# Expert blocks of 128 slots in place of 256, scatter-adds in turn into two buffers, weights loaded where the expert changes, padding rows not gathered

## The chip, the cores and the metric

The kernel runs on one core of a Trainium2 chip. The metric is the time of one execution on the device, in microseconds (us). Engines go by these names: PE is TensorE (matrix products), DVE is VectorE, ACT is ScalarE, POOL is GpSimd, SP is SyncE, which here only issues DMAs.

## What is computed

The input is 4 batches of 512 tokens with 512 channels. Four residual stages follow one another: a selective scan over a context, a feed-forward with ternary weights, an attention with two groups of keys, and a mixture of experts. The change touches the last one:

```python
scores = jax.nn.sigmoid(x @ gate_w)
topk_w, topk_i = jax.lax.top_k(scores, TOP_K)
topk_w = topk_w / (jnp.sum(topk_w, axis=-1, keepdims=True) + 1e-20)
combine = jnp.sum(jax.nn.one_hot(topk_i, N_EXP, dtype=topk_w.dtype) * topk_w[..., None], axis=1)
g = jnp.einsum('td,edf->tef', x, wg)
u = jnp.einsum('td,edf->tef', x, wu)
act = jax.nn.silu(g) * u
routed = jnp.einsum('tef,efd,te->td', act, wd, combine)
```

There are 2048 tokens, 32 experts with 192 hidden channels, and 6 experts for each token, so 12288 pairs of a token and an expert. A shared expert is added for all tokens. All of it is float32.

## The kernel before

Everything up to the routing is dense work that the change leaves alone, except for two clears and a few small steps beside it. What matters is the last stage.

**Preparation.** ACT normalizes the tokens (L659) and SP stores them to the DRAM table `Hd` (L394), in two buffers of one batch each, so that the third batch's normalization waits for the first one's stores. Ahead of these stores SP issues the shared expert's weights (L384, L385) and two stores of zeros (L387, L388), which fill the rows behind the 2048 real ones in `Hd` and in `out`. DVE has cleared the source of the zeros (L1319). Then PE and ACT compute the gate, and DVE picks the six experts and computes for each pair a slot number. Each expert's slots begin at a multiple of `BLK`. POOL scatters token number and weight of each pair into the list `listd` (L476, 96 indirect DMAs), which comes back as the table `meta` (L414). The list was filled before with padding rows: they point behind the real tokens and have weight 0. In the meantime PE computes the shared expert, and SP stores its sum with the residual to `out`. DVE also computes for each block which expert it belongs to (`expert_i`, L1404 to L1407).

**The loop over blocks.** There are `NBLK` = 79 blocks of `BLK` = 256 slots, enough for any routing; blocks behind the last used slot are padding and go to the last expert. Each block takes these steps; u is the buffer, s mod 2:

- SP loads the expert's up-weights `wgu` (gate and up side by side, 768 KB, L407) when the split of the block before last has ended, then the down-weights `wdn` (384 KB, L409), likewise. Before each pair of loads it reads the expert's number into a register (L405).
- POOL copies the block's token numbers out of `meta` (L490), waits for its own copy, and issues two gathers of 128 rows of 2 KB from `Hd` into `G` (L494).
- PE turns the rows (L970), ACT and DVE copy them out of PSUM as a high and a low part (L709, L1420). The weights are split in the same way (L702 and L1428 for `wgu`, L693 and L1448 for `wdn`), in every block. A product is then three matmuls, high by high, high by low, low by high (L977).
- PE computes gate and up, ACT the silu (L689), DVE the product (L1443). PE turns that (L997), ACT and DVE split it (L684, L1433), and PE multiplies by the down-weights.
- DVE and ACT scale the two halves of 128 rows by the pairs' weights into `Yb` (L1457, L717).
- POOL copies the token numbers again (L506) and issues two indirect DMAs that add the rows of `Yb` onto `out` in DRAM (L512).

The engines meet only by semaphores. The order on each engine is written out by hand: PE turns the activations of block s-1, then does up of s, turns the tokens of s+1, then down of s-1 (`block_pe`). ACT and DVE follow that order (`block_act`, `block_dve`) with the split of the down-weights in the middle of the turn, between the two halves of the silu. POOL alternates between the gather for s+1 and the adds for s-2 (`block_dmas`). The adds for a block wait until all adds before it have landed, since two of them may hit the same token:

```python
ge(pool, added, 32 * s)
pool.tensor_copy(aidx[:, :, 0], meta[:, ds2(s), 0]).then_inc(aidx_ready, 1)
```

`steps` runs a step function over all blocks: a few written out, the middle in a hardware loop of two blocks, the rest written out.

## Time and profile before

| what | us |
| --- | --- |
| median of 3 runs | 2853.95 |
| lowest and highest run | 2853.08, 2890.66 |
| span of the profiled execution | 2874.6 |
| first up-projection of a block starts at | 2038.24 |
| last one starts at | 2844.98 |

The profile is of one execution, and the page gives its span alone as its time. The span runs from the first instruction to the last. In the views, "idle" is the time in which an engine had nothing to run, with the event that ended it; the time of a DMA from issue to landing is the time from the start of its instruction to the last byte. An engine's instruction can overlap with the next by some 0.1 us, so durations in a row may add up to slightly more than the distance of the starts. On POOL an indirect DMA's row is the work of describing its rows, and the transfer itself follows.

### The profile page before, as it was taken

The page shows a single profiled execution, that of the slowest core. Times are in us where ns is not written, and L with a number is a line of the kernel's source. Part 1 is how long each engine was busy: PE and PEld are TensorE (multiplying, and loading weights), DVE is VectorE, ACT ScalarE, POOL GpSimd, SP SyncE. Part 2 cuts the span into 40 slices and gives each one's busy share as a digit, 9 for nine tenths or more (in the row PEclk, how much of TensorE's full clock was granted, in tenths as well). Part 3 has the DMA queues.
Part 4 walks back from the last instruction along what each step waited for, and adds up shares of the span by engine and source line. Part 5 has one row for each costly group of instructions (what it writes and reads, how often), then busy time and mean ns, then how long its engine had stood idle before and what let it go on. Part 6 is the DMA issues. An engine that isn't in the chain of part 4 may idle for free.

```text
span 2874.6 us, 30068 instructions
## 1 busy us (share of the span) xinstructions
PE 2335.7 (81%) x8735; PEld 1380.7 (48%) x8740; DVE 1790.1 (62%) x2159; ACT 1118.5 (39%) x2355; POOL 1005.1 (35%) x790
## 2 busy tenths in 40 slices
PE   3668998567999576999665999897688889888886
PEld 1223443223444233444222444643587778787775
DVE  7994564995464897465699456351465556565553
ACT  3332552432453432454332345200354445454443
POOL 1440120350121252021053022047566556655554
PEclk7788898688899677899688899899799999999998
DMA  4000000000000000000000000202588789887876
GB/s 164 0 0 0 8 1 1 0 0 1 8 1 2 0 0 1 10 1 1 1 0 0 0 1 1 106 30 63 148 238 206 204 217 241 210 212 206 209 199 130
DMA packets 68942, 202.94 MB, mean 71 GB/s; under 512 B 11697, under 2 KB 12209, under 8 KB 68194
## 3 DMA queue, kind: packets, MB, share of 16 engines
q0 software_dynamic: 38464, 82.96, 14.3%
q1 hardware_dynamic: 30370, 118.69, 12.0%
q8 instruction: 49, 0.80, 0.1%
q14 instruction: 59, 0.48, 0.1%
HBM read 150.50 MB, written 51.12 MB: 70 GB/s over the span
## 4 chain that ended last, share of the span: by engine, by line
PE 39%; DVE 20%; issue 16%; DMA 15%; POOL 7%; ACT 2%; POOLq 1%; DVEq 0%; ACTq 0%; SPq 0%
DVE arena L1162 14%; DMA out<-region,aidx 12%; PE ps L857 9%; PE ps L880 8%; PE ps L869 5%; POOL listd L476 3%; POOL out L512 3%; DMA region<-Hd,gidx 3%; PE ps L897 2%; PE ps L822 2%; PE ps L800 2%; PE ps L977 1%; PE ps L834 1%; PE ps L828 1%; PE ps L808 1%
## 5 line engine op out<-in xcount | busy, mean ns | idle before, releaser
L782 PE MATMUL ps<-arena,ident 128*128 128x512 f32 x512 | 330.0, 803 | 174.6 <-POOL arena L463 141.9
L463 POOL TENSOR_TENSOR arena<-arena,Cr 128x2048 f32<-128x2048 f32 (+1 forms) x64 | 276.8, 4325 | 527.2 <-DVE arena L1162 527.2
L469 POOL TENSOR_TENSOR arena<-arena,prob_scale 128x496 f32<-128x496 f32 x128 | 129.6, 1012 | 834.5 <-DVE prob_scale L1262 834.5
L1162 DVE TENSOR_TENSOR_SCAN arena<-arena 128x2048 f32<-128x2048 f32 x64 | 407.8, 6372 | 0.0
L977 PE MATMUL ps<-wgup,GTp 128*128 128x384 f32 x1896 | 353.8, 341 | 4.2 <-DVE GTp L1420 4.2
L977 PEld LDWEIGHTS ps<-wgup,GTp 128*128 128x128 f32 x1896 | 330.5, 190 | 4.8 <-DVE GTp L1420 4.8
L512 POOL DMA_INDIRECT out<-region,aidx x158 | 284.1, 1798 | 112.7 <-POOL aidx L506 58.2
L1256 DVE TENSOR_REDUCE nm<-ps 128x2 f32<-128x992 f32 x128 | 152.5, 1191 | 250.4 <-PE ps L857 250.4
L782 PEld LDWEIGHTS ps<-arena,ident 128*128 128x128 f32 x512 | 124.8, 257 | 354.7 <-POOL arena L463 173.0
L857 PE MATMUL ps<-arena 32*128 32x512 f32 x512 | 267.2, 673 | 12.7 <-ACT arena L637 12.7
L977 PE MATMUL ps<-wdnp,aTp 96*128 96x512 f32 x948 | 266.3, 435 | 1.6 <-DVE aTp L1433 1.6
L880 PE MATMUL ps<-arena 128*32 128x256 f32 x1024 | 247.7, 390 | 0.0
L970 PE MATMUL ps<-ident,region 128*128 128x128 f32 x632 | 99.4, 308 | 144.6 <-DMA region<-Hd,gidx 144.4
L977 PEld LDWEIGHTS ps<-wdnp,aTp 96*128 96x128 f32 x948 | 195.1, 213 | 42.1 <-DVE aTp L1433 1.9
L1420 DVE TENSOR_TENSOR GTp<-ps,GTp 128x1024 fp32r<-128x1024 f32 x79 | 96.8, 1225 | 173.6 <-ACT GTp L709 173.6
L647 ACT ACTIVATE arena<-ps 128x512 f32<-128x512 f32 x128 | 76.4, 597 | 311.2 <-PE ps L869 311.2
L494 POOL DMA_INDIRECT region<-Hd,gidx x158 | 160.1, 1013 | 96.4 <-POOL gidx L490 65.0
L1428 DVE TENSOR_TENSOR wgup<-region,wgup 128x1536 fp32r<-128x1536 f32 x79 | 139.0, 1759 | 80.0 <-ACT wgup L702 51.9
L635 ACT ACTIVATE arena<-ps,nm 128x496 f32<-128x496 f32 x256 | 172.8, 675 | 11.7 <-DVE nm L1257 11.7
L578 ACT ACTIVATE Cr<-ps 128x512 f32<-128x512 f32 x64 | 38.1, 596 | 346.2 <-PE ps L757 346.2
L570 ACT ACTIVATE arena<-arena,negA 128x511 f32<-128x511 f32 x256 | 162.9, 709 | 10.1 <-DVE arena L1162 6.4
L869 PEld LDWEIGHTS ps<-ident,arena 128*128 128x128 f32 x1024 | 115.3, 146 | 100.8 <-issue 98.6
(234 smaller groups left out, 3653.2 us busy)
## 6 DMA issues: line engine op xcount, KB each, us to landing
region<-in_w_gu SPq DMA_DIRECT2D x79, 768.0 KB, 6.1
region<-in_w_dn SPq DMA_DIRECT2D x79, 384.0 KB, 4.3
Hd<-arena SPq DMA_DIRECT2D x16, 256.0 KB, 5.9
out<-X SPq DMA_DIRECT2D x16, 256.0 KB, 2.0
X<-in_x SPq DMA_DIRECT2D x1, 3072.0 KB
region<-Hd,gidx POOLq DMA_INDIRECT x158, 5.2
out<-region,aidx POOLq DMA_INDIRECT x158, 6.1
ctx<-in_ctxT SPq DMA_DIRECT2D x4, 512.0 KB, 3.5
```

The source lines that it names most:

```text
L463: pool.tensor_tensor(hs[n % 3][:, e:], hs[n % 3][:, e:], Cr[:, n % 2, :].unsqueeze(1).to_broadcast([P, KT - e, L]), ALU.mult).then_inc(hc_ ...
L494: pool.indirect_dma_start(G[:, u, q], None, Hd, bass.IndirectOffsetOnAxis(gidx[:, u, q, 0:1].bitcast(U32), 0))\
L512: pool.indirect_dma_start(out, bass.IndirectOffsetOnAxis(aidx[:, q, 0:1].bitcast(U32), 0), Yb[:, u, q], None, compute_op=ALU.add).then_inc ...
L570: i = act.activation(dA[n % 2][:, e, 1:L], delta[:, e, 1:L], ACT.Exp, scale=negA[:, e * DS + n:e * DS + n + 1])
L635: act.activation(Pr[:, s, q, 0:MAIN], ps[:, bank, 0:MAIN], ACT.Exp, bias=nm[:, s, q:q + 1], accum_out=esum[:, s, q:q + 1])
L782: i = pe.matmul(ps[:, e, :], ident[:, :], hs[n % 3][:, e], start=(n == 0), stop=(n == DS - 1))
L857: i = pe.matmul(ps[:, 2 * (it % 2) + q, :], qk[rows, tile, t * P:(t + 1) * P], qk[rows, KT + tile, :], start=True, stop=True)
L869: i = pe.transpose(ps[:, 4 + q, j * P:(j + 1) * P], Pr[:, it % 2, q, j * P:(j + 1) * P], ident[:, :])
L880: i = pe.matmul(ps[rows, 6 + tile // 2, (tile % 2) * 2 * P:(tile % 2 + 1) * 2 * P], Vn[:, j, h * HD:(h + 1) * HD], PT[:, it % 2, :, j * P: ...
L977: ins = pe.matmul(out, a(pa), w(pw), start=(first and i == 0), stop=(last and i == 2))
L1162: dve.tensor_tensor_scan(flat(hs[n % 3]), flat(dA[n % 2]), flat(dBu[n % 2]), 0.0, ALU.mult, ALU.add).then_inc(scan_done.sem, 1)
L1256: dve.tensor_reduce(nm[:, s, 0:2], ps[:, 2 * s:2 * s + 2, 0:MAIN], AX.X, ALU.max, negate=True)
```

## The change

- A block has 128 slots, and there are 127 blocks. Each gathers once, has one up- and one down-product, and adds once. `G` and `Yb` have four buffers, the turned tokens and activations two. `steps` now loops over four blocks at a time.
- Blocks of even number add to `out`, those of odd number to a new DRAM buffer `out2` (2176 rows). An add waits only for the adds to the same buffer. `out2` is cleared by one more DMA on SP, from an SBUF tile of zeros, behind the two smaller stores of zeros and ahead of those of `Hd`. At the end POOL issues one DMA that adds `out2` onto `out`.
- SP reads a second register, `fresh_i`, for each block: 1 if the expert differs from that of the block two before, which used the same weight buffer. Both weight loads depend on it. The split of the weights runs in every block as before. The first two blocks' loads now stand behind the load of `meta`.
- The gather has a bounds check that leaves out rows behind the last token. `G` is cleared once by DVE, so that a row left out holds finite numbers.
- POOL gathers for s+2 in place of s+1. All scaling is ACT's. The split of the down-weights moves to the end of the turn, behind the turned tokens of s+1.

```diff
-BLK = 256
-NBLK = 79
+BLK = 128
+NBLK = 127
...
-    G = carve(5120, 2, 2, DM)
-    Yb = carve(9216, 2, 2, DM)
+    G = carve(5120, 4, DM)
+    Yb = carve(7168, 4, DM)
...
+    AT_BANK = (4, 7)
+    GTp = two_parts("GTp", P, 2, KT, BLK)
...
+    aTp = two_parts("aTp", FH, 2, 2, BLK)
...
+    out2 = nc.dram_tensor("out2", [NT * P + BLK, DM], F32, kind="Internal").ap()
...
+    added = [sem(f"added{c}") for c in range(2)]
+    merged, g_zeroed = sem("merged"), sem("g_zeroed")
...
+        for s in range(8):
+            step(s, s // 4, s % 4)
+        with eng.Fori(2, last) as r:
+            for u in range(4):
+                step(4 * r + u, r, u)
+        for s in range(4 * last, NBLK):
+            step(s, s // 4, s % 4)
...
-            sp.dma_start(Hd[NT * P:NT * P + BLK, :].rearrange("(a p) d -> p a d", p=P), zero_rows).then_inc(zeros_stored, 16)
-            sp.dma_start(out[NT * P:NT * P + BLK, :].rearrange("(a p) d -> p a d", p=P), zero_rows).then_inc(zeros_stored, 16)
+            sp.dma_start(Hd[NT * P:NT * P + BLK, :], zero_rows).then_inc(zeros_stored, 16)
+            sp.dma_start(out[NT * P:NT * P + BLK, :], zero_rows).then_inc(zeros_stored, 16)
+            sp.dma_start(out2.rearrange("(t p) d -> p t d", p=P), zero_rows.unsqueeze(1).to_broadcast([P, NT + 1, DM]))\
+                .then_inc(zeros_stored, 16)
...
+                fresh = sp.value_load(fresh_i[0:1, ds1(s)], min_val=0, max_val=1)
                 ge(sp, wgu_lo, s - 1)
-                sp.dma_start(wgu[:, u], w_gu[e]).then_inc(wgu_loaded[u], 16)
+                sp.dma_start(wgu[:, u % 2], w_gu[e], cond=fresh).then_inc(wgu_loaded[u % 2], 16)
                 ge(sp, wdn_lo, s - 1)
-                sp.dma_start(wdn[0:FH, u], w_dn[e]).then_inc(wdn_loaded[u], 16)
-
-            for s in range(2):
-                load_weights(s, 0, s)
+                sp.dma_start(wdn[0:FH, u % 2], w_dn[e], cond=fresh).then_inc(wdn_loaded[u % 2], 16)
+
             sp.wait_ge(scattered, 16 * NT * TOPK)
             sp.dma_start(meta[:, :, :], listd.rearrange("(p n) c -> p n c", p=P)).then_inc(meta_loaded, 16)
-            steps(sp, load_weights, 2, NBLK - 1)
-            sp.wait_ge(added, 16 * 2 * NBLK)
+            steps(sp, load_weights)
+            sp.wait_ge(merged, 16)
...
-            def gather(s, u, r):
-                ge(pool, gt_ready, s - 1)
-                ge(pool, gathered[u], 32 * r)
-                pool.tensor_copy(gidx[:, u, :, 0], meta[:, ds2(s), 0]).then_inc(gidx_ready, 1)
+            def gather(s, r, u):
+                if no_block(s):
+                    return
+                ge(pool, gathered[u], 16 * r)
+                pool.tensor_copy(gidx[:, u:u + 1], meta[:, ds1(s), 0]).then_inc(gidx_ready, 1)
+                ge(pool, gt_ready, s - 3)
                 pool.wait_ge(gidx_ready, s + 1)
                 settle()
-                for q in range(2):
-                    pool.indirect_dma_start(G[:, u, q], None, Hd, bass.IndirectOffsetOnAxis(gidx[:, u, q, 0:1].bitcast(U32), 0))\
-                        .then_inc(gathered[u], 16)
+                pool.indirect_dma_start(G[:, u], None, Hd[0:NT * P, :],
+                                        bass.IndirectOffsetOnAxis(gidx[:, u:u + 1].bitcast(U32), 0),
+                                        bounds_check=NT * P - 1, oob_is_err=False).then_inc(gathered[u], 16)
+
+            def add(s, r, u):
+                if no_block(s):
+                    return
+                ge(pool, added[u % 2], 16 * half(r, u))
+                pool.tensor_copy(aidx[:, u:u + 1], meta[:, ds1(s), 0]).then_inc(aidx_ready, 1)
+                pool.wait_ge(aidx_ready, s + 1)
+                pool.wait_ge(y_done, s + 1)
+                settle()
+                pool.indirect_dma_start((out, out2)[u % 2], bass.IndirectOffsetOnAxis(aidx[:, u:u + 1].bitcast(U32), 0), Yb[:, u], None,
+                                        compute_op=ALU.add).then_inc(added[u % 2], 16)
 
             def block_dmas(s, r, u):
-                if not isinstance(s, int) or 1 < s + 1 < NBLK:
-                    gather(s + 1, 1 - u, r if u == 0 else r + 1)
-                if not isinstance(s, int) or s >= 2:
-                    add(s - 2, u)
-
-            def add(s, u):
-
-                ge(pool, added, 32 * s)
-                pool.tensor_copy(aidx[:, :, 0], meta[:, ds2(s), 0]).then_inc(aidx_ready, 1)
-                pool.wait_ge(aidx_ready, s + 1)
-                pool.wait_ge(y_d, s + 1)
-                pool.wait_ge(y_a, s + 1)
-                settle()
-                for q in range(2):
-                    pool.indirect_dma_start(out, bass.IndirectOffsetOnAxis(aidx[:, q, 0:1].bitcast(U32), 0), Yb[:, u, q], None,
-                                            compute_op=ALU.add).then_inc(added, 16)
+                gather(s + 2, r + (u + 2) // 4, (u + 2) % 4)
+                add(s - 2, r if u >= 2 else r - 1, (u + 2) % 4)
 
             gather(0, 0, 0)
-            gather(1, 1, 0)
+            gather(1, 0, 1)
             pool.wait_ge(out_stored, 16 * NT)
-            steps(pool, block_dmas, 0, NBLK - 1)
+            steps(pool, block_dmas)
             for s in range(NBLK - 2, NBLK):
-                add(s, s % 2)
+                add(s, s // 4, s % 4)
+            pool.wait_ge(added[0], 16 * ((NBLK + 1) // 2))
+            pool.wait_ge(added[1], 16 * (NBLK // 2))
+            pool.dma_start(out[0:NT * P, :], out2[0:NT * P, :], accum_op=ALU.add, max_dma_last_dim=8192).then_inc(merged, 16)
...
-            def block_act(s, r, u):
-                if not isinstance(s, int) or s >= 1:
-                    act.wait_ge(at_ready, s)
-                    ge(act, y_ready, 2 * (s - 1))
-                    act.activation(aTp[:, 0, 0], ps[0:FH, 4, :].rearrange("p (f l) -> p f l", f=2), ACT.Copy).then_inc(at_hi, 1)
-                split_up(s + 1, r if u == 0 else r + 1, 1 - u)
-                for q in range(2):
-                    act.wait_ge(gu_ready, 2 * s + q + 1)
-                    ge(act, act_done, 2 * (s - 1) + q + 1)
-                    act.activation(act_s[:, q, :], ps[:, 2 + q, 0:FE], ACT.Silu).then_inc(silu_done, 1)
-                    if q == 0:
-                        act.wait_ge(wdn_loaded[u], 16 * (r + 1))
-                        ge(act, y_ready, 2 * (s - 1))
-                        act.activation(wdnp[:, u, 0], wdn[0:FH, u], ACT.Copy).then_inc(wdn_hi, 1)
-                turned(s + 1)
-                scaled(s - 1, 1 - u)
...
+                act.wait_ge(wgu_loaded[u % 2], 16 * (half(r, u) + 1))
+                ge(act, gu_ready, s - 1)
+                act.activation(wgup[:, u % 2, 0], wgu[:, u % 2], ACT.Copy).then_inc(wgu_hi, 1)
+
+            def split_down(s, r, u):
+                act.wait_ge(wdn_loaded[u % 2], 16 * (half(r, u) + 1))
+                ge(act, y_ready, s - 1)
+                act.activation(wdnp[:, u % 2, 0], wdn[0:FH, u % 2], ACT.Copy).then_inc(wdn_hi, 1)
...
+                ge(act, added[u % 2], 16 * (half(r, u) - 1))
...
+            def block_act(s, r, u):
+                before = (r if u else r - 1, (u - 1) % 4)
+                turned_act(s - 1, u - 1)
+                split_up(s + 1, r + (u + 1) // 4, (u + 1) % 4)
+                act.wait_ge(gu_ready, s + 1)
+                ge(act, act_done, s - 1)
+                act.activation(act_s[:, u % 2, :], ps[:, 2 + u % 2, 0:FE], ACT.Silu).then_inc(silu_done, 1)
+                turned(s + 1, u + 1)
+                split_down(s, r, u)
+                scaled(s - 1, *before)
...
+            dve.memset(G[:, :, :], 0.0).then_inc(g_zeroed, 1)
...
-            chain(dve.tensor_reduce(expert_f[:, :], le[:, :, :], AX.X, ALU.add))
-            dve.tensor_scalar(expert_i[:, :], expert_f[:, :], float(NE - 1), None, ALU.min).then_inc(expert_ready, 1)
+            chain(dve.tensor_reduce(expert_f, le[:, :, :], AX.X, ALU.add))
+            chain(dve.tensor_scalar(expert_f, expert_f, float(NE - 1), None, ALU.min))
+            dve.tensor_copy(expert_i[:, :], expert_f)
+            dve.memset(fresh_i[:, 0:2], 1)
+            dve.tensor_tensor(fresh_i[:, 2:NBLK], expert_f[:, 2:NBLK], expert_f[:, 0:NBLK - 2], ALU.not_equal).then_inc(expert_ready, 1)
...
+                turned_act(s - 1, u - 1)
+                split_up(s + 1, u + 1)
+                dve.wait_ge(silu_done, s + 1)
+                ge(dve, at_ready, s - 1)
+                dve.tensor_tensor(act_m[:, u % 2, :], act_s[:, u % 2, :], ps[:, 2 + u % 2, FE:2 * FE], ALU.mult).then_inc(act_done, 1)
+                turned(s + 1, u + 1)
+                split_down(s, u)
```

PE's steps keep their order, each for 128 slots (`turn_act`, `up`, `turn_tokens`, `down`), and DVE's `turned`, `split_up` and `turned_act` change in their buffers only.

On POOL, one block of the hardware loop before. `aidx` and `gidx` are the token numbers for an add and for a gather, `meta` the table they come from, `region` holds `G` and `Yb`:

```order
L303 ISA [waits gt_ready]
L490 ISA [waits gathered0]
L490 COPY gidx<-meta 128x2
L491 REGISTER_ALU
L494 DMA region<-Hd,gidx 128x512 [waits gidx_ready]
L494 DMA region<-Hd,gidx 128x512
L303 REGISTER_ALU
L506 ISA [waits added]
L506 COPY aidx<-meta 128x2
L512 DMA out<-region,aidx 2304x512 [waits y_a,aidx_ready,y_d]
L512 DMA out<-region,aidx 2304x512
```

And now one block of 128 slots in the same place (L497 and L509 are the copies, L501 the gather, L513 the add):

```order
L497 ISA [waits gathered3]
L497 COPY gidx<-meta 128x1
L499 REGISTER_ALU [waits gt_ready]
L501 DMA region<-Hd,gidx 128x512 [waits gidx_ready]
L509 ISA [waits added1]
L509 COPY aidx<-meta 128x1
L513 DMA out<-region,aidx 2176x512 [waits aidx_ready,y_done]
```

Both copies and both waits for them stay, for half as many slots; one of two gathers and one of two adds is gone, and the wait names one of two semaphores for adds.

On SP, one block of the loop before (L405 reads the expert's number, L407 and L409 load the weights):

```order
L405 TENSOR_LOAD expert_i
L405 ISA x2
L407 ISA [waits wgu_lo]
L407 DMA region<-in_w_gu 128x1536
L409 ISA [waits wdn_lo]
L409 DMA region<-in_w_dn 96x1024
```

And now:

```order
L412 TENSOR_LOAD expert_i
L412 ISA x2
L413 REGISTER_ALU
L413 TENSOR_LOAD fresh_i
L413 ISA x2
L415 ISA [waits wgu_lo]
L415 DMA region<-in_w_gu 128x1536
L417 ISA [waits wdn_lo]
L417 DMA region<-in_w_dn 96x1024
```

A second load of a register stands between the down-weights of one block and the up-weights of the next.

On ACT, one block of the loop before: `aTp` are the split activations (L684), `wgup` and `wdnp` the split weights (L702, L693), `arena` the silu (L689), `GTp` the turned tokens (L709), `region` the scaled output (L717):

```order
L684 ACTIVATE aTp<-ps 96x512 [waits y_ready,at_ready]
L700 ISA
L702 ACTIVATE wgup<-region 128x1536 [waits gu_ready,wgu_loaded0]
L687 REGISTER_ALU
L689 ACTIVATE arena<-ps 128x192 [waits act_done,gu_ready]
L693 ACTIVATE wdnp<-region 96x1024 [waits y_ready,wdn_loaded1]
L687 REGISTER_ALU
L689 ACTIVATE arena<-ps 128x192 [waits act_done,gu_ready]
L707 REGISTER_ALU
L303 REGISTER_ALU [waits gt_ready]
L709 ACTIVATE GTp<-ps 128x1024 [waits gu_ready]
```

And now, in the order of L712, L693, L729, L705, L698 and L721:

```order
L712 ACTIVATE aTp<-ps 96x256 [waits y_ready,at_ready]
L693 ACTIVATE wgup<-region 128x1536 [waits gu_ready,wgu_loaded1]
L729 ACTIVATE arena<-ps 128x192 [waits act_done,gu_ready]
L703 REGISTER_ALU
L705 ACTIVATE GTp<-ps 128x512 [waits gu_ready,gt_ready]
L698 ACTIVATE wdnp<-region 96x1024 [waits y_ready,wdn_loaded0]
L721 ISA [waits y_ready,added1]
L721 ACTIVATE region<-ps,meta 128x512
```

The split of `wdnp` has moved behind the copy of `GTp`.

## Rows read from the trace of the kernel before

**Rows 1.** First line of the page.
```profile
span 2874.6 us, 30068 instructions
```
**Rows 2.** Timeline: start us, us, engine, line, operation, count; first and last up-projection.
```profile
2038.24 1.97 PE L977 MATMUL ps<-wgup,GTp 128*128 128x384 f32 x5 [2.37 <-DVE GTp L1420]
...
2844.98 4.43 PE L977 MATMUL ps<-wgup,GTp 128*128 128x384 f32 x24
```
**Rows 3.** Chain of waits around 2110 us: start us, us, what.
```profile
2108.58 6.52 DMA out<-region,aidx
2116.90 1.39 issue
2118.30 5.43 DMA out<-region,aidx
```
**Rows 4.** Timeline of POOL over one fast block.
```profile
2517.13 1.62 POOL L512 DMA_INDIRECT out<-region,aidx  x1 [0.88 <-POOL aidx L506]
2519.06 1.90 POOL L512 DMA_INDIRECT out<-region,aidx  x1 [0.30 <-issue]
2520.40 0.76 POOL L490 COPY gidx<-meta 128x2 int32 x1
2522.04 1.00 POOL L494 DMA_INDIRECT region<-Hd,gidx  x1 [0.88 <-POOL gidx L490]
...
2524.96 0.18 POOL L506 COPY aidx<-meta 128x2 int32 x1 [0.62 <-DMA out<-region,aidx]
```
**Rows 5.** Timeline of PE, starts of two turns of the loop.
```profile
2514.64 0.60 PE L997 MATMUL ps<-ident,arena 128*96 128x128 f32 x4
...
2522.91 0.60 PE L997 MATMUL ps<-ident,arena 128*96 128x128 f32 x4
```
**Rows 6.** DMA queues, 2100 to 2875 us: packets, MB, share of 16 engines.
```profile
q0 software_dynamic: 32960, 76.56, 49.1%
q1 hardware_dynamic: 18032, 82.98, 31.5%
```
**Rows 7.** By lines, from 1700 us: shapes, count, busy us, mean ns, idle before.
```profile
L1428 DVE TENSOR_TENSOR wgup<-region,wgup 128x1536 fp32r<-128x1536 f32 x79 | 139.0, 1759 | 80.0 <-ACT wgup L702 51.9 <-DMA meta<-listd 27.9
L702 ACT ACTIVATE wgup<-region 128x1536 fp32r<-128x1536 f32 x79 | 117.0, 1481 | 18.4 <-DMA region<-in_w_gu 18.4
L1448 DVE TENSOR_TENSOR wdnp<-region,wdnp 96x1024 fp32r<-96x1024 f32 x79 | 97.6, 1236 | 1.8 <-ACT wdnp L693 1.8
L693 ACT ACTIVATE wdnp<-region 96x1024 fp32r<-96x1024 f32 x79 | 83.6, 1058 | 0.0
L1443 DVE TENSOR_TENSOR arena<-arena,ps 128x192 f32<-128x192 f32 x158 | 54.5, 345 | 5.7 <-ACT arena L689 5.6
L717 ACT ACTIVATE region<-ps,meta 128x512 f32<-128x512 f32 x79 | 54.3, 688 | 183.5 <-PE ps L977 113.9 <-DMA out<-region,aidx 69.7
L1433 DVE TENSOR_TENSOR aTp<-ps,aTp 96x512 fp32r<-96x512 f32 x79 | 54.3, 687 | 114.1 <-ACT aTp L684 112.2 <-ACT aTp L726 1.9
L689 ACT ACTIVATE arena<-ps 128x192 f32<-128x192 f32 x158 | 51.1, 323 | 62.2 <-PE ps L977 62.2
L678 ACT ACTIVATE arena<-ps 128x512 f32<-128x512 f32 x12 | 7.2, 597 | 110.0 <-PE ps L932 110.0
```
**Rows 8.** SP's timeline, one pair of issues; then landing times of all 79 L407.
```profile
2505.82 0.34 SPq L409 DMA_DIRECT2D region<-in_w_dn  x1
2507.02 0.34 SPq L407 DMA_DIRECT2D region<-in_w_gu  x1
...
DMA to landing us min/median/max: 4.4/6.1/8.5
```
**Rows 9.** SP's timeline, first store of zeros; chain of waits, first `Hd` stores.
```profile
1831.77 0.40 SPq L387 DMA_DIRECT2D Hd<-region  x1
...
1835.19 11.01 DMA Hd<-arena
```
**Rows 10.** GpSimd's DMA queue from 2842 to 2874 us.
```profile
q0 software_dynamic: 1120, 2.03, 44.5%
```

212 lines of the change are left out of this document (89 added, 123 removed).

## The prediction

> **What bounds the kernel now.** I read four views in this order. The page's first line gives the profiled execution a span of 2874.6 us [rows 1]; it is 0.7% over the median of the runs, 2853.95 us, so the sum is made against 2874.6 and carried over as a ratio. The timeline comes next: the first and last up-projections of a block on TensorE start at 2038.24 and 2844.98 us [rows 2]. There are 79 blocks, hence 78 turns in 806.7 us, 10.34 us for a block of 256 slots. After the last one 29.6 us are left, and all of it is touched by the change: 29% of the span.
>
> In the chain of waits the same piece returns in nearly every turn: the landing of a scatter-add, 6.52 and 5.43 us in the two pieces shown, then 1.4 us in which GpSimd copies indices and waits for itself [rows 3]. That is one serial loop. All adds go to one output, so a block's adds may start only after the block before has landed. GpSimd's timeline gives the rest of the loop: index copy 0.18, wait 0.88, first add issued in 1.62, gap 0.30 [rows 4]. With 6.0 us of landing, the mean of the two pieces, this is 9.0 us, nearest of all candidates to 10.34. TensorE, where nothing holds it, starts two turns 8.3 us apart (2514.64 and 2522.91) [rows 5]. The DMA engines are full for 49.1 + 31.5 = 80.6% of 2100 to 2875 us [rows 6]. So the scatter loop sets the turn, and TensorE, GpSimd and the DMA engines are close behind it.
>
> **The change part by part.**
>
> *Slots and turns.* Slots fall from 79 x 256 = 20224 to 127 x 128 = 16256, so all work that goes by rows falls by 20%. The turns rise from 79 to 127, and each still splits a whole set of weights into its two parts, fresh or not.
>
> *What a turn of 128 costs.* ScalarE: 1.48 + 1.06 (weights), 0.69 (scaled output, now ScalarE's alone), 0.60 for a 128x512 copy out of PSUM, 0.32 for the silu and about 0.37 for the 96x256 copy, which lies between the 0.32 of 192 columns and the 0.60 of 512 [rows 7]. Sum 4.5 us. VectorE: 1.76 + 1.24 (weights), 0.69, 0.35 and about 0.42 for 96x256, between the last two, sum 4.45 us [rows 7]. TensorE: half of the 8.3 us above, 4.2 us [rows 5]. GpSimd, from the fast turn: from the start of the last add of a group to the end of the next index copy 2520.40 + 0.76 - 2519.06 = 2.1 us, wait 0.88, one gather 1.00, copy 0.18, wait 0.88: 5.0 us [rows 4]. The second add and second gather of the old turn are gone, but the copies and self-waits now occur for every 128 slots. The adds alternate between two buffers, so an add waits for the landing of the add before the last: 0.18 + 0.88 + 1.62 + 6.0 = 8.7 us for two blocks, 4.3 us for one, no longer the longest. Thus GpSimd with 5.0 us leads four loops of 4.2 to 4.5 us that feed one another in order. I take 5.3 us: 6% over the longest, where the old turn stood 15% over its 9.0; the DMA engines will be less full. Ends: 5.0 (nothing but GpSimd) and 6.0 (the old 15% and a gather at the add's price on some turns). 126 turns x 5.3 = 668 us.
>
> *The bounds check on the gather.* No row shows one. The nearest rows are GpSimd's gather at 1.00 and its add at 1.62 us [rows 4]; I take the gather's own 1.00, and half of the way to 1.62 is in the 6.0 above. The transfers of skipped rows save DMA time that hides behind the turn.
>
> *Weights where the expert changes.* From the routing that the reference computes on these inputs, the 32 experts fill 112 blocks; 15 are padding. Expert number s differs from s-2 in 64 blocks, which stand in 31 runs, 30 of two and one of four. 64 loads in place of 79 unload the DMA engines, a gain that nothing waits for. But the loads are now late. SyncE issues the up-weights of block s+3 after the down-weights of s+2, and these wait until VectorE has split the down-weights of block s, which the new order puts at the very end of its turn. Count from the moment t when ScalarE ends the up-weights' split: VectorE ends the four steps after it (1.76, 0.35, 0.69, 1.24) at t+4.1. SyncE then needs 1.2 us from the down issue to the up issue with one register load (2505.82 to 2507.02) [rows 8]; with two I take 2.3 (ends 1.2 and 4). Landing 4.4 / 6.1 / 8.5 us (least, median, most) [rows 8]; with emptier DMA engines I take 5.5. So the weights are there at t+11.9. ScalarE wants them at t + 2 x 5.3 - 1.48 = t+9.1. It stands 2.8 us. The second load of a run was issued before that stall and profits from it, so it costs nothing; a run of four pays twice. That is 32 stalls. Some 0.5 us of each is taken out of slack that GpSimd's longer loop leaves: 32 x 2.3 = 74 us. Ends: 0 and 32 x 4.3 = 138 us.
>
> *Before the loop.* The second buffer is cleared by a transfer of 17 x 256 KB = 4.46 MB; 0.52 MB of other zeros goes. It stands on SyncE's queue ahead of the stores of the normalized rows, and ScalarE already waits 11.01 us for the first of these on the chain of waits [rows 9]. From the first zeros' issue at 1831.77 to the end of that wait, 14.4 us, go by their shapes 2.36 MB of weights, 1.05 MB of zeros and 2.1 MB of stores, 380 GB/s, so 3.9 MB more is +10 us (ends 0 and 18). VectorE's larger clear and SyncE's later first weights, +1 to 2 us each, lie beside that wait and beside the first gather; I count them at nothing; if that cover is gone, they cost those 2 to 4 us. The start of the loop up to the first up-projection stays as it is.
>
> *The end.* From the last up-projection: up 2.2, transposes and copies 2, down 1.5, scale and index work 2, add 1.6, landing 5.5, about 15 us where 29.6 stood. Then the two buffers are merged, 4.19 MB added in one DMA, with nothing beside it. No row shows such a transfer. While only adds run, 2.03 MB keep the engines busy for 44.5% of 32 us, 143 GB/s [rows 10]; at that rate 29 us, with issue and completion 31. Ends: 14 us, if the long pieces move like the plain weight loads (82.98 MB in 31.5% of 775 us, 340 GB/s [rows 6]), and 60. The Trainium skill (DMA: Bandwidth & Descriptors, "Anatomy of one DMA — SWDGE (gpsimd) path") fits a GpSimd DMA by 2.0 us plus its bytes at 436 GB/s; by that the merge would be 11.6 us and the forecast 19 us lower. The adds' own rate speaks against it here, since an add reads what it adds to.
>
> *Sum.* +10 before; turns and stalls 668 + 74 - 807 = -65; end 15 + 31 - 30 = +16. That makes -39: 2836 us of span, 0.9865 of the old one, 2815 us against the median.
>
> **The rivals.**
>
> *Weights in time (faster).* If the new turn finds nearly free DMA engines, landing is 4.4 and the second register load hides: t + 4.1 + 1.2 + 4.4 = t+9.7, a stall of 0.6 us, and the turn sits on GpSimd's 5.0: 630 + 19 us. Then -132 us, about 2722. For it: 4.4 us has occurred, and the DMA engines' work per slot falls. Against: the add and gather traffic per us stays what it was. The Trainium skill (DMA: Bandwidth & Descriptors, "Latency and other measured facts") puts most of a DMA's fixed cost down to the memory's latency, lower under light load; that speaks for this rival, and 4.4 against 8.5 us for one size agrees.
>
> *GpSimd's gather grows (slower).* If the bounds check makes the issue of a gather dearer, GpSimd's loop alone sets the turn and swallows the stalls. It is slower by over 2% when 126 turns exceed 838 us, at 6.65 us a turn, so when a gather costs 1.65 us more than its 1.00. At 2 us more: 126 x 7.0 = 882, +101, about 2955 us. For it: the accumulating form already costs 0.6 us more than the plain one. Against: the check is one comparison per row.
>
> *Stalls in full (within 2%).* Landing 6.1 and two slow register loads (3.2) give 4.3 us x 32 = 138, turns of 5.5 give 693: +50, about 2903 us.
>
> *The skip does not skip.* If the condition saved no transfer, all 127 loads would run and every second turn would wait: (4.1 + 2.3 + 5.5 + 1.5) / 2 = 6.7 us a turn, 844 us, +64, about 2918.
>
> **How the numbers follow.** Forecast 0.42 (2770 to 2860), weights in time 0.25, stalls in full 0.18, gather 0.12, no skip 0.03. Faster or slower by over 2% (about what a measurement of this kernel can tell from no change) means under 2797 or over 2911. Faster: 0.25 and a quarter of the forecast's share, 0.35. Slower: 0.12, nearly all of the no-skip case and some of the stalls in full, 0.18. The rest, 0.47, is within. The range 2725 to 2935 leaves out part of the fast rival and of the gather's.
>
> **What would show it.** Right: adds no longer the piece that returns in the chain; GpSimd's gather at 1.0 us; ScalarE's up-weights split idle on the weight load some 32 times for 2 to 3 us, never twice in a run of two; turns of 5.3 us outside the stalls and in the 15 padding blocks; the first wait for the row stores at 21 us; a last transfer of some 30 us alone. Wrong: a gather above 2 us; a turn over 6 us without a wait for weights; stalls in every block or in none; a merge beyond 60 us.

## The result, and the profile after

The changed kernel takes 2889.91 us (median of 4 runs, 2884.67 to 2898.1); the kernel before, on the same chip, 2853.51 us. The ratio is 1.0127 with a 95% interval of 1.0069 to 1.0186. Some executions of the kernel before, such as the one of 2890.66 us, fall in a slower state, and all ratios here leave them out, so they are not the plain quotients of the medians. The forecast was 2815 us, 0.9865: the time moved by about as much, the other way. The interval excludes no change, though the slowdown is within the 2% that the forecast called no change.

The page's first line, and from TensorE's timeline the first and the last up-projection of a block:

```profile
span 2884.8 us, 30023 instructions
...
2040.64 4.21 PE L988 MATMUL ps<-wgup,GTp 128*128 128x384 f32 x12 [1.41 <-DVE GTp L1427]
...
2844.46 2.37 PE L988 MATMUL ps<-wgup,GTp 128*128 128x384 f32 x12
```

Against [rows 1, 2] the stretches are these:

| stretch, us | before | predicted | after |
| --- | --- | --- | --- |
| issue of the shared weights to first up-projection | 207.7 | +10 | 217.2 (+9.5) |
| first to last up-projection | 806.7 | 742 | 803.8 |
| one turn | 10.34 | 5.9 with stalls | 6.38 |
| last up-projection to the end | 29.6 | 46 | 40.3 |

The ends of the stage came out near the forecast. The loop gained 3 us where 65 were forecast. (The dense part ahead of the stage happened to be 7.2 us shorter in this profiled execution, so the first up-projection starts only 2.4 us later than before.)

What the engines waited for from 2050 us on: engine, what waited, for what; us in total, times, longest.

```profile
ACT wgup L693 <- DMA region<-in_w_gu: 123.0, 45, 5.7
PE ps L982 <- DMA region<-Hd,gidx: 110.6, 43, 5.6
...
POOL aidx L509 <- DMA out<-region,aidx: 0.6, 1, 0.6
```

The landing of an add, for which GpSimd waited 60 times and 122.0 us over the loop of before (a row of this view for that kernel), holds it once, for 0.6 us. In its place stand two waits of like size: ScalarE's for up-weights, and TensorE's for gathered rows. The second one leads to GpSimd, which issues the gathers. Its rows, grouped by line, from 2050 us on (count, busy us, mean ns, idle before):

```profile
L513 POOL DMA_INDIRECT out<-region,aidx x127 | 261.8, 2061 | 124.9 <-POOL aidx L509 79.9 <-ACT region L721 28.5 <-issue 9.5
...
L501 POOL DMA_INDIRECT region<-Hd,gidx x122 | 176.1, 1443 | 108.6 <-POOL gidx L497 95.1 <-issue 10.8 <-DMA out<-region,aidx 2.6
...
L497 POOL COPY gidx<-meta 128x1 int32 (+1 forms) x122 | 135.7, 1112 | 0.0
...
L509 POOL COPY aidx<-meta 128x1 int32 (+1 forms) x126 | 71.3, 565 | 0.6 <-DMA out<-region,aidx 0.6
```

The gather costs 1.44 us on average where 1.00 was taken, the add 2.06 where 1.62 was, the copies 1.11 and 0.57 where [rows 4] had 0.76 and 0.18. A padding block near the end shows why the copies grew. No weights are loaded and no rows gathered there, so nothing should hold GpSimd. This is the timeline of GpSimd and VectorE over one turn (start us, us, engine, line):

```profile
2798.61 1.60 POOL L513 DMA_INDIRECT out<-region,aidx  x1 [0.85 <-POOL aidx L509]
...
2799.67 1.66 POOL L497 COPY gidx<-meta 128x1 int32 x1
2800.07 1.22 DVE L1440 TENSOR_TENSOR wdnp<-region,wdnp 96x1024 fp32r<-96x1024 f32 x1 [0.25 <-ACT wdnp L698]
...
2802.20 1.07 POOL L501 DMA_INDIRECT region<-Hd,gidx  x1 [0.88 <-POOL gidx L497]
2802.45 1.76 DVE L1435 TENSOR_TENSOR wgup<-region,wgup 128x1536 fp32r<-128x1536 f32 x1 [0.82 <-ACT wgup L693]
2803.27 0.99 POOL L509 COPY aidx<-meta 128x1 int32 x1
...
2805.13 1.60 POOL L513 DMA_INDIRECT out<-region,aidx  x1 [0.87 <-PE ps L982]
```

Compare the ends. The copy of the gather's indices ends at 2801.33, VectorE's split of the down-weights at 2801.29. The copy of the add's indices ends at 2804.26, the split of the up-weights at 2804.21. Both copies are 0.8 to 0.9 us longer than they need be, and the turn is 6.52 us here. Of the 227 copies between 2100 and 2835 us, 106 take over 0.15 us more than the shortest of their kind, and each of these ends within 0.12 us of the end of a split.

The issues of the indirect DMAs follow a pattern as sharp. One gather and the split under which it starts:

```profile
2102.82 1.76 DVE L1435 TENSOR_TENSOR wgup<-region,wgup 128x1536 fp32r<-128x1536 f32 x1 [3.58 <-ACT wgup L693]
2103.57 1.94 POOL L501 DMA_INDIRECT region<-Hd,gidx  x1 [0.88 <-POOL gidx L497]
```

The gather ends 0.93 us after the split. In the same stretch 45 of 114 gathers start while a split runs, and 44 of them end 0.93 to 0.95 us after its end; of 63 such adds, out of 114, 61 end 1.46 to 1.49 us after it. The three others start within 0.01 us of the split. All gathers that start outside a split take 1.07 us, and all such adds 1.60 or 1.61. So an issue that meets a running split still has 0.94 of its 1.07 us (gather) or 1.48 of its 1.60 us (add) to do when the split ends.

### The profile page after: what moved, and what is told of

Its sections match the earlier page's. It is cut to its first block and busy times, and to the rows that moved or that the text cites. A ratio compares the mean times of both kernels' runs of the same rounds, so it can differ in the third digit from the quotient of the medians.

```text
span 2884.8 us, 30023 instructions
## 1 busy us (share of the span) xinstructions
PE 2265.0 (79%) x7991; PEld 1273.0 (44%) x7996; DVE 1849.0 (64%) x2245; ACT 1249.4 (43%) x2564; POOL 1105.0 (38%) x825
## 5 line engine op out<-in xcount | busy, mean ns | idle before, releaser
L1435 DVE TENSOR_TENSOR wgup<-region,wgup 128x1536 fp32r<-128x1536 f32 x127 | 224.1, 1764 | 248.3 <-ACT wgup L693 247.3
L988 PE MATMUL ps<-wgup,GTp 128*128 128x384 f32 x1524 | 328.1, 367 | 12.7 <-DVE GTp L1427 12.1
L513 POOL DMA_INDIRECT out<-region,aidx x127 | 261.8, 2061 | 124.9 <-POOL aidx L509 79.9
L988 PEld LDWEIGHTS ps<-wgup,GTp 128*128 128x128 f32 x1524 | 287.7, 206 | 35.3 <-DVE GTp L1427 26.2
L693 ACT ACTIVATE wgup<-region 128x1536 fp32r<-128x1536 f32 x127 | 188.2, 1482 | 167.9 <-DMA region<-in_w_gu 167.8
L988 PE MATMUL ps<-wdnp,aTp 96*128 96x512 f32 x762 | 235.2, 450 | 1.4 <-DVE aTp L1447 1.4
L501 POOL DMA_INDIRECT region<-Hd,gidx x127 | 182.7, 1439 | 113.1 <-POOL gidx L497 97.8
L982 PE MATMUL ps<-ident,region 128*128 128x128 f32 x508 | 90.1, 306 | 149.0 <-DMA region<-Hd,gidx 148.7
L988 PEld LDWEIGHTS ps<-wdnp,aTp 96*128 96x128 f32 x762 | 151.5, 213 | 28.4 <-DVE aTp L1447 1.6
L1440 DVE TENSOR_TENSOR wdnp<-region,wdnp 96x1024 fp32r<-96x1024 f32 x127 | 154.5, 1216 | 12.5 <-ACT wdnp L698 11.2
## 6 DMA issues: line engine op xcount, KB each, us to landing
out<-out POOLq DMA_DIRECT2D x1, 4096.0 KB, 22.9
```

What stands on the lines that cost most here:

```text
L501: pool.indirect_dma_start(G[:, u], None, Hd[0:NT * P, :], bass.IndirectOffsetOnAxis(gidx[:, u:u + 1].bitcast(U32), 0), bounds_check=NT * P ...
L513: pool.indirect_dma_start((out, out2)[u % 2], bass.IndirectOffsetOnAxis(aidx[:, u:u + 1].bitcast(U32), 0), Yb[:, u], None, compute_op=ALU. ...
L693: act.activation(wgup[:, u % 2, 0], wgu[:, u % 2], ACT.Copy).then_inc(wgu_hi, 1)
L988: ins = pe.matmul(out, a(pa), w(pw), start=(first and i == 0), stop=(last and i == 2))
L1435: dve.tensor_tensor(wgup[:, u % 2, 1], wgu[:, u % 2], wgup[:, u % 2, 0], ALU.subtract).then_inc(wgu_lo, 1)
```

## The experiments

The first theory, A, is that GpSimd's reads of SBUF (the copies, and the indices which an indirect DMA's issue reads) stand still while VectorE runs an operation with two operands in SBUF, which the two weight splits are. The rivals were B, that the bounded gather and its skipped rows keep GpSimd busy, and C, that the late up-weights alone set the turn. Lines are those of each run's own kernel. The kernel before ran beside each group: 2870.08 us in the first, 2865.92 in the second, 2867.30 in the third, so ratios to it are compared, and the stretches inside the profiled executions.

### psum_split: the splits' first operand out of PSUM

```diff
-                dve.tensor_tensor(wgup[:, u % 2, 1], wgu[:, u % 2], wgup[:, u % 2, 0], ALU.subtract).then_inc(wgu_lo, 1)
+                dve.tensor_tensor(wgup[:, u % 2, 1], ps[:, 1 - u % 2, 0:1].unsqueeze(2).to_broadcast([P, KT, 2 * FE]), wgup[:, u % 2, 0],
+                                  ALU.subtract).then_inc(wgu_lo, 1)
```

and likewise for the down-weights.

> VectorE's two weight splits take their first operand from one PSUM column in place of the weights in SBUF; they stay as long, and the low parts of the weights are other numbers (the kernel leaves out that part of the computation). Theory A (GpSimd's index copies and DMA issues read SBUF and are held up while VectorE runs an instruction with two SBUF inputs): the copies fall from means of 1.09 and 0.55 us to 0.75 and 0.2, the issues of gather and add from 1.47 and 2.08 to 1.07 and 1.6, the turn of a padding block from 6.6 to about 5.0, the mean turn from 6.38 to about 5.7, and the time to about 2800. Theory B (the bounded gather and its skipped rows keep GpSimd busy): nothing on GpSimd changes, padding turns stay at 6.6, time 2890. Theory C (the late up-weights alone): time 2890 as well, with 46 waits for them.

Measured: 2866.34 us, ratio 0.9967 (0.9928 to 1.0007). The view by lines of this run:

```profile
L1435 DVE TENSOR_TENSOR wgup<-ps,wgup 128x1536 fp32r<-128x1536 f32 x126 | 221.4, 1758 | 224.4 <-ACT wgup L693 223.5 <-PE ps L988 0.9
L513 POOL DMA_INDIRECT out<-region,aidx x127 | 203.4, 1602 | 292.6 <-ACT region L721 229.5 <-POOL aidx L509 43.0 <-issue 13.7
L693 ACT ACTIVATE wgup<-region 128x1536 fp32r<-128x1536 f32 x126 | 186.7, 1482 | 146.3 <-DMA region<-in_w_gu 146.3
L501 POOL DMA_INDIRECT region<-Hd,gidx x123 | 131.8, 1071 | 109.6 <-POOL gidx L497 95.1 <-issue 10.8 <-DMA out<-region,aidx 2.6
L497 POOL COPY gidx<-meta 128x1 int32 (+1 forms) x122 | 90.2, 739 | 0.0
L509 POOL COPY aidx<-meta 128x1 int32 (+1 forms) x127 | 27.2, 214 | 0.4 <-DMA out<-region,aidx 0.3
```

VectorE's split takes as long as ever (1758 against 1764 ns), yet all four of GpSimd's operations are at their free values: 1.60, 1.07, 0.74, 0.21. No gather of 116 and no add of 115 is lengthened now, though 43 of each still start while a split runs. A padding turn is 4.8 us, with adds at 2782.87 and 2787.67. So it is shown that a split with both operands in SBUF lengthens GpSimd's copies and issues; that it does so at GpSimd's reads is the theory's reading of it. B is gone with it, since the bounds check is still there. The size missed: 2800 us and turns of 5.7 us were expected, and the loop lasts 776.4 us, 6.16 a turn and only 27 us less. GpSimd now idles 229.5 us for the scaled output, and ScalarE 146.3 us for up-weights.

### act_index: ScalarE copies the indices

```diff
-                pool.tensor_copy(gidx[:, u:u + 1], meta[:, ds1(s), 0]).then_inc(gidx_ready, 1)
-                pool.tensor_copy(aidx[:, u:u + 1], meta[:, ds1(s), 0]).then_inc(aidx_ready, 1)
+                act.activation(aidx[:, u:u + 1], meta[:, ds1(s), 0], ACT.Copy).then_inc(aidx_ready, 1)
...
+                act.activation(gidx[:, u:u + 1], meta[:, ds1(s), 0], ACT.Copy).then_inc(gidx_ready, 1)
...
```

The first stands ahead of the scaling of a block's output, the second, for block s+3, ahead of the split of the down-weights. With the copies GpSimd loses its waits for itself too, so this edit takes more away than the hold-ups of the copies.

> The two index copies of a block move from GpSimd to ScalarE. Theory A: GpSimd loses two copies, two self-waits and half of its hold-ups, and its loop falls from 6.4 to about 4.3 us, under ScalarE's, which grows to 5.0; padding turns 5.1 us, mean turn 5.8, time about 2820. Theory B: the work of the bounded gather is still GpSimd's, padding turns fall by the self-waits alone to about 5.5 only if it does not outlast them, else stay at 6.6. Theory C: time 2880 to 2890, since the waits for up-weights stay.

Measured: 2871.98 us, ratio 0.9997 (0.996 to 1.0033), loop 783.9 us. Gathers average 1.05 us and adds 1.74; the copies cost ScalarE 0.20 us each. The wait for up-weights is 143.1 us. About 2820 us were expected, so this missed in the same way. With everything computed that the changed kernel computes, it gives the same picture as psum_split.

### early_up: up-weights ahead of the down-weights before them

```diff
+            def load_up(s, u):
...
                 e = sp.value_load(expert_i[0:1, ds1(s)], min_val=0, max_val=NE - 1)
                 fresh = sp.value_load(fresh_i[0:1, ds1(s)], min_val=0, max_val=1)
                 ge(sp, wgu_lo, s - 1)
                 sp.dma_start(wgu[:, u % 2], w_gu[e], cond=fresh).then_inc(wgu_loaded[u % 2], 16)
+
+            def load_weights(s, r, u):
+                load_up(s + 1, u + 1)
+                e = sp.value_load(expert_i[0:1, ds1(s)], min_val=0, max_val=NE - 1)
+                fresh = sp.value_load(fresh_i[0:1, ds1(s)], min_val=0, max_val=1)
                 ge(sp, wdn_lo, s - 1)
...
+            load_up(0, 0)
```

> SyncE issues the up-weights of block s+1 ahead of the down-weights of block s, so they wait for the split of block s-1 alone. Theory C: the 168 us of ScalarE's waits for up-weights fall below 30, and the time falls by 75 us or more to 2810. Theory A: the waits for weights vanish as well, but GpSimd's loop of 6.4 us sets the turn, and the time falls by 0 to 30 us.

Measured: 2874.07 us, ratio 1.0018 (0.9972 to 1.0065), loop 787.7 us. The view by lines:

```profile
L700 ACT ACTIVATE wgup<-region 128x1536 fp32r<-128x1536 f32 x125 | 185.0, 1480 | 1.3 <-DMA region<-in_w_gu 1.2
L508 POOL DMA_INDIRECT region<-Hd,gidx x122 | 172.0, 1410 | 108.6 <-POOL gidx L504 95.1 <-issue 10.8 <-DMA out<-region,aidx 2.7
L504 POOL COPY gidx<-meta 128x1 int32 (+1 forms) x122 | 140.7, 1153 | 0.0
```

The wait for up-weights is gone, 1.2 us of 123, and the loop is only 16 us shorter, with TensorE waiting 153.6 us for gathers. So C alone falls too.

### no_bounds: the gather without its bounds check

```diff
-                pool.indirect_dma_start(G[:, u], None, Hd[0:NT * P, :],
-                                        bass.IndirectOffsetOnAxis(gidx[:, u:u + 1].bitcast(U32), 0),
-                                        bounds_check=NT * P - 1, oob_is_err=False).then_inc(gathered[u], 16)
+                pool.indirect_dma_start(G[:, u], None, Hd,
+                                        bass.IndirectOffsetOnAxis(gidx[:, u:u + 1].bitcast(U32), 0)).then_inc(gathered[u], 16)
```

> The gather has no bounds check and fetches the padding rows too. Theory B: its issue falls from 1.07 (least) and 1.47 (mean) to 0.97 and 1.0, and the copy behind it to 0.2; the time falls by 50 us or more. Theory A: the least falls by 0.05 to 0.1 us and the mean stays 0.4 above it; the time stays within 15 us of 2890.

Measured: 2878.06 us, ratio 1.0081 (1.0049 to 1.0113). The gather's least duration is 0.98 us and its median 1.00, with the check 1.03 and 1.07; its mean is 1.45, and the copies stay at 1.17 and 0.60. B falls: the check costs 0.05 to 0.07 us. The ratio lies within the interval of the changed kernel's.

### index_early and split_early: both limiters removed

Two slower-than-hoped single edits allow two readings: each theory is worth little, or two limiters of nearly the same length stand side by side, so that either removal exposes the other. These runs tell them apart. index_early is act_index and early_up together; split_early is psum_split and early_up (the low parts of the weights are left out as in psum_split).

> Both edits at once: ScalarE copies the indices, and SyncE issues a block's up-weights ahead of the down-weights before it. Alone, each left the time from the first to the last up-projection at 784 to 788 us, 6.2 us a turn. Theory (two limiters side by side, GpSimd's index copies and issues held up by VectorE's splits, and up-weights that come late): with both gone the turn falls to what padding blocks show without hold-ups, 4.8 us, or to ScalarE's sum of 4.5 plus two index copies of about 0.3, 5.1; with some idling 5.0 to 5.4, so 630 to 680 us from first to last up-projection and about 2755 us (2735 to 2790) in all. ScalarE's wait for up-weights falls from 143 us to under 30. Rival 1 (a third loop stands right behind the two: gathers' landing, or the chain scale, add, next buffer): the turn stays above 5.8 us, 2820 us or more, and the waits name the add's landing or the gather's. Rival 2 (the issues themselves, which ScalarE's copies do not take away from VectorE's splits, are what is held up): gathers stay at 1.4 and adds at 1.9 us on average, the turn is 5.6 to 6.0.

> VectorE's two weight splits take their first operand from a column of PSUM (this leaves the low part of the weights out of the products), and SyncE issues up-weights early. Theory of two limiters: gidx copy 0.74, aidx copy 0.20, gather 1.07, add 1.6 us as with the PSUM operand alone, so GpSimd's loop is 4.8 us; the wait for up-weights is gone; turn 4.9 to 5.2, 617 to 655 us from first to last up-projection, about 2735 us (2715 to 2765). It should be at or below the run with ScalarE's index copies, since ScalarE has two small copies less and the issues are free. Rival (a third limiter): turn above 5.8, 2820 us or more.

Measured: 2750.33 us, ratio 0.9621 (0.9549 to 0.9693), and 2751.45 us, ratio 0.9620 (0.9547 to 0.9692). Both lie in the ranges expected. The loop is 658.7 and 665.6 us. First and last up-projection of index_early, its waits (from 2050 us on), and the loop by windows (us; busy us of each engine with its instructions; granted clock; DMA share; GB/s):

```profile
2041.61 3.73 PE L1003 MATMUL ps<-wgup,GTp 128*128 128x384 f32 x12 [1.41 <-DVE GTp L1442]
...
2700.26 2.37 PE L1003 MATMUL ps<-wgup,GTp 128*128 128x384 f32 x12
```

```profile
ACT arena L740 <- PE ps L1003: 56.7, 65, 2.4
ACT wgup L697 <- DMA region<-in_w_gu: 35.4, 24, 2.7
...
PE ps L997 <- DMA region<-Hd,gidx: 3.0, 3, 1.7
```

```profile
2041.61:2700.26 658.65, 581.99 (x3018) 488.18 (x3018) 521.35 (x628) 545.83 (x1002) 350.99 (x248) 0.97 0.81 198
```

Alone, the edits shortened the loop by 20 (act_index) and 16 us (early_up); together by 145. The turn is 5.23 us, TensorE is busy for 88% of it (582 of 659 us), and no wait is left that comes near the earlier two. The up-weights are not quite out of the way: the chain of waits from 2100 to 2640 us is still 27.3% their landing. Rival 2 of the expectation, issues that stay held up, does not show in the time. The gathers average 1.06 us, but by their timing: released by ScalarE's index copy, all but 6 of 112 start outside a split or with at most 0.13 us of it left, and those 6 take up to 1.72 us. The adds are still held up a little (1.76 against 1.60). In split_early, where no issue is held up, the loop is no shorter, and the two ways of freeing GpSimd agree within 7 us.

### one_buffer and no_skip: what two parts of the change are worth

one_buffer adds everything to `out`. The clear of the second buffer and ScalarE's wait for a free `Yb` change accordingly.

```diff
-                ge(pool, added[u % 2], 16 * half(r, u))
+                ge(pool, added[0], 16 * s)
...
-                pool.indirect_dma_start((out, out2)[u % 2], ...
+                pool.indirect_dma_start(out, ...
...
-            pool.dma_start(out[0:NT * P, :], out2[0:NT * P, :], accum_op=ALU.add, max_dma_last_dim=8192).then_inc(merged, 16)
```

> All adds go to the one output again in one chain, each after the landing of the one before; no second buffer, no clear of it, no merge. If the serial loop of adds is what the second buffer removed, its turn is 0.55 + 0.9 + 2.0 + 5.9 (copy, wait, issue, landing), 9.3 us for 128 slots: 126 turns give 1175 us in place of 804, less 10 us at the front and 25 at the end, about 3225 us (3150 to 3300). Rival (adds of 128 rows land so fast that their chain hides behind GpSimd's other work and the late weights, and the second buffer only costs its clear and merge): turn of 6.4 to 6.8 us, 2855 to 2905 us.

Measured: 2950.86 us, ratio 1.0319 (1.0234 to 1.0403); loop 888.5 us, 7.05 a turn. Its wait and the adds' landing, counted from the start of the issue:

```profile
POOL aidx L507 <- DMA out<-region,aidx: 149.7, 110, 3.9
```
```profile
DMA to landing us min/median/max: 4.4/5.4/8.8
```

The serial loop is back in 110 turns, but not at the 9.3 us that gave the expected 3225: my sum added the issue (2.0) to a landing that contains it. Copy 0.46, wait 0.88 and landing 5.4 are 6.7. The second buffer shortens the loop by 85 us here and costs 13 at the front (217.2 us from the issue of the shared weights to the first up-projection against 204.3) and 10 at the end.

no_skip loads the weights for every block, and so also drops the second register load.

```diff
-                fresh = sp.value_load(fresh_i[0:1, ds1(s)], min_val=0, max_val=1)
                 ge(sp, wgu_lo, s - 1)
-                sp.dma_start(wgu[:, u % 2], w_gu[e], cond=fresh).then_inc(wgu_loaded[u % 2], 16)
+                sp.dma_start(wgu[:, u % 2], w_gu[e]).then_inc(wgu_loaded[u % 2], 16)
```

and likewise for the down-weights.

> Each block loads its weights, 127 loads in place of 64. If late up-weights cost a wait of 3 to 4 us whenever a load is really made, there are 110 to 127 waits in place of 46, and the turn is that of a split, its wait and the DMA's landing over two blocks: (4.1 + 2.0 + 6.5 + 1.5) / 2 = 7.0 us, 885 us in place of 804, about 2970 us (2930 to 3040). Rival (GpSimd's held-up loop of 6.4 to 6.6 us hides the waits; then skipping loads gains nothing): 2880 to 2910 us.

Measured: 2959.05 us, ratio 1.0339 (1.0261 to 1.0417); loop 883.0 us, 7.01 a turn, at the 885 expected.

```profile
ACT wgup L692 <- DMA region<-in_w_gu: 267.2, 118, 5.5
```

A wait in nearly every block. Skipping is worth 79 us on top of the held-up GpSimd loop; what it would be worth without the hold-ups was not run.

### late_clear_3 and merge_4k: the two ends

late_clear_3 is index_early with the clear of the second buffer issued behind the stores of the normalized rows; merge_4k is that with `max_dma_last_dim=1024` in place of 8192 in the last transfer.

```diff
-            sp.dma_start(out2.rearrange("(t p) d -> p t d", p=P), zero_rows...).then_inc(zeros_stored, 16)
             with sp.Fori(0, B // 2) as r:
...
+            sp.dma_start(out2.rearrange("(t p) d -> p t d", p=P), zero_rows...).then_inc(zeros_stored, 16)
             with sp.Fori(0, B) as b:
```

> As the run with ScalarE's index copies and early up-weights (2750 us), and the clear of the second buffer is issued behind the stores of the normalized rows. If the clear's 4.35 MB ahead of these stores cost the front 10 us, the stretch from the issue of the shared weights to the first scatter of the list falls from about 79 to 69 us, ScalarE's wait for the first stores from 16.7 to about 8.5 us, and the kernel takes about 2740 us. Rival: the clear, moved behind the stores, now stands in the way of the list's scatters and of the shared expert's stores by as much, and the distance from the first store of zeros to the first up-projection stays: 2750 us.

> As late_clear_3, and the last transfer, which adds the second buffer to the first, is cut into pieces of 4 KB in place of 32 KB at most. The prediction priced it at 29 us by the rate of the adds' 2 KB rows (143 GB/s); it took 22.9 to 23.1 us. If the long pieces are what makes it faster than that rate, the landing grows to 26 to 30 us. Rival: reading what is added to sets the rate whatever the length, and the queue cuts long pieces anyway: the landing stays at 22 to 24 us. Either way the rest is as in late_clear_3.

Measured: 2744.02 us, ratio 0.9591 (0.951 to 0.9671), and 2739.74 us, ratio 0.9553 (0.9478 to 0.9628). As whole times the three last versions can't be told apart; their stretches can. ScalarE's wait for the first stores, in the changed kernel and in late_clear_3 (ACT's timelines), then the page's row of the last transfer in late_clear_3 and in merge_4k:

```profile
1848.96 5.75 ACT L667 ACTIVATE arena<-X,nmr,rstd 128x512 f32<-128x512 f32 x8 [16.65 <-DMA Hd<-arena]
```
```profile
1835.49 2.93 ACT L671 ACTIVATE arena<-X,nmr,rstd 128x512 f32<-128x512 f32 x4 [4.50 <-DMA Hd<-arena]
```
```profile
out<-out POOLq DMA_DIRECT2D x1, 4096.0 KB, 22.8
```
```profile
out<-out POOLq DMA_DIRECT2D x1, 4096.0 KB, 26.6
```

From the issue of the shared weights to the first scatter of the list it is 65.8 us with the late clear, 78.7 with the early one: 12.9 us, and 11.9 of them arrive at the first up-projection. Pieces of 4 KB make the merge 3.8 us longer than pieces of up to 32 KB. The first store's wait fell further than the 8.5 us expected, and the 10 us of gain at the front became 12.

## Why the prediction was wrong

*The bound of before: right.* The adds' serial loop set the turn. Restored alone, it sets it again (one_buffer), at 7.05 us for 128 slots. One reading beside it was off: the 1.4 us after a landing [rows 3] are not index copy and self-wait: GpSimd's timeline has the next block's first add issued from 2116.37 on, and they lie between it and the second add at 2118.30; the sum of 9.0 us does not use them. And the 8.7 us for two blocks counts an add's issue twice, as the landing is measured from its start; it should be 7.1, or 3.5 for one. Neither changes which loop leads.

*The turn of 128, 5.3 us: the first step that failed.* "From the fast turn [...] 5.0 us" summed GpSimd's durations as if they were its own, and "Ends: 5.0 [...] and 6.0" held no term for the two engines disturbing each other. Free of that, GpSimd's loop is 4.8 us in padding blocks (psum_split), and the whole loop, with the hold-ups gone and the weights early, is 665.6 us, 5.28 a turn (split_early), where 5.3 was forecast. With it, the padding turn is about 6.5 us (6.2 to 6.7 in the six turns after 2785.88 us). Over the whole loop GpSimd was busy 572.8 us in the changed kernel and 379.9 in psum_split: 193 us, 1.5 us a turn, are time in which it stood still inside an instruction. The change made this worse in two ways which the prediction named and did not join: it splits 127 sets of weights in place of 79, and it copies indices and waits for each 128 slots. The Trainium skill (SBUF — State Buffer, "Who interferes with whom") states that a VectorE instruction with two SBUF inputs contends with a GpSimd instruction that reads SBUF, and that the shared ports are an exclusive lock. By that rule, which I did not weigh, 2.98 us of splits in a turn lie in wait for GpSimd's reads; the trace agrees for the copies, which end 0.04 to 0.05 us after a split, and so does psum_split. The issues of the indirect DMAs lose some 100 of the 193 us. The same section says that `tensor_tensor`, which the splits are, was not seen to stall a DMA; here it lengthens the issues, and the measurement decides.

The trace of before had this too. Its rows by line, from 1700 us on:

```profile
L512 POOL DMA_INDIRECT out<-region,aidx x158 | 284.1, 1798 | 112.7 <-POOL aidx L506 58.2 <-ACT region L717 27.6 <-issue 25.7
...
L494 POOL DMA_INDIRECT region<-Hd,gidx x158 | 160.1, 1013 | 96.4 <-POOL gidx L490 65.0 <-issue 31.1 <-DMA out<-region,aidx 0.3
...
L506 POOL COPY aidx<-meta 128x2 int32 (+1 forms) x79 | 28.5, 361 | 133.6 <-DMA out<-region,aidx 133.2
```

The add's mean is 1.80 us where 1.62 was read [rows 4], the copy's 0.36 where 0.18 was. These means, set beside the durations from a picked turn, would have shown it, and so would the second add of [rows 4] itself, 1.90 us. The gather's mean, 1.01, would not: only 3 of 140 were held up between 2100 and 2835 us. One of them lies 14 us ahead of [rows 4], in the timelines of VectorE and of GpSimd:

```profile
2502.51 1.76 DVE L1428 TENSOR_TENSOR wgup<-region,wgup 128x1536 fp32r<-128x1536 f32 x1 [0.68 <-ACT wgup L702]
```
```profile
2501.59 1.01 POOL L494 DMA_INDIRECT region<-Hd,gidx  x1 [0.88 <-POOL gidx L490]
2502.91 2.21 POOL L494 DMA_INDIRECT region<-Hd,gidx  x1 [0.30 <-issue]
```

Two gathers of one shape take 1.01 and 2.21 us; the long one begins 0.4 us after a split has begun.

*The weights' stalls, 32 × 2.3 = 74 us: right in kind, half in size, the second step that failed.* Measured are 45 waits of 2.7 us, 123.0 us, in the changed kernel, and 56 of 2.6, 146.3 us, where GpSimd is free. The averages mix two kinds. In psum_split, by ScalarE's timeline from 2052 us on, every first load of a run is waited for, 29 times and 3.9 us each, against 2.8 in the prediction's working and 2.3 after its discount; and 26 later loads of a run, which were to cost nothing, are waited for by 1.1 us each. One stall of the first kind, from the timelines of ScalarE, VectorE and SyncE there:

```profile
2537.52 1.48 ACT L693 ACTIVATE wgup<-region 128x1536 fp32r<-128x1536 f32 x1
...
2541.57 1.21 DVE L1441 TENSOR_TENSOR wdnp<-ps,wdnp 96x1024 fp32r<-96x1024 f32 x1
...
2543.04 0.07 SPq L417 DMA_DIRECT2D region<-in_w_dn  x1
...
2545.16 0.36 SPq L415 DMA_DIRECT2D region<-in_w_gu  x1
...
2550.47 1.48 ACT L693 ACTIVATE wgup<-region 128x1536 fp32r<-128x1536 f32 x1 [3.38 <-DMA region<-in_w_gu]
```

ScalarE's split ends at 2539.00, which is t. VectorE ends its work at t+3.8, SyncE issues the down-weights, which are skipped, 0.3 later, and the up-weights 2.1 after that; they are there 5.3 later, at t+11.5, where 11.9 was forecast. ScalarE was ready at t+8.1, not t+9.1. On average the weights came at t+12.5 and ScalarE was ready at t+8.5. From VectorE's end to the up issue, with two register loads between, it took 2.1 us in the median, near the 2.3 taken.

*How much each step is worth.* The loop missed by 62 us. psum_split has the stalls and no hold-ups: it lies 34 us above the forecast 742, and the hold-ups add the other 27 in the changed kernel. But the shares depend on the order. With hold-ups and no stalls (early_up) the loop is 788 us, 120 over the 668 of the turns alone, and the stalls add only 16. Without the hold-ups the kernel is level with the one before (psum_split, 0.9967), still 1% above the forecast ratio.

*Adding turns and stalls: wrong as well.* "Some 0.5 us of each is taken out of slack" treated GpSimd's loop as near-constant and the stalls as added to it. In the runs, the two overlap. Each by itself makes a loop of 776 to 788 us, both together 804, neither 659 to 666.

*Before the loop, +10: right in sum.* +9.5, with the store's wait at 16.65 us where 21 was foreseen. The clear itself costs more, 12 to 13 us (late_clear_3 and one_buffer), and some 3 to 4 us are gained elsewhere at the front, which the forecast did not have.

*The end: 46 predicted, 40.3 measured.* From the last up-projection to the merge's issue it took 15.3 us where 15 was forecast. The merge was sized at 31 us, 29 of them by the rate of 2 KB rows, and landed 22.9 us after its issue began, 183 GB/s; 4 KB pieces give 26.6. So the longer pieces account for 3.8 of the 8 us between the two, and the rest is open. By an estimate from the Trainium skill's fit (DMA: Bandwidth & Descriptors, "Anatomy of one DMA — SWDGE (gpsimd) path") it would have been 11.6; the trace does not bear that out for a transfer that adds.

*The rivals.* "Weights in time" needed a landing of 4.4 us; at the first loads of a run it was 5.6 us in the median (psum_split). "Stalls in full" gave 2903 us, nearest to the result, but its turn of 5.5 with 138 us of stalls added to it is not what happened: free of hold-ups, 146 us of stalls raise the loop by 111, from 665.6 to 776.4 us. The nearness is luck. The gather that grows did grow, by 0.4 us, for a cause other than the bounds check. "No skip" was priced at 6.7 us a turn; made on purpose, it is 7.0. The sum of the misses closes: loop +62, front -7 (of it the shorter dense part), end -6, together the 49 us between 2836 and 2884.8.
